# Shared expert: one routed batch instead of two ahead of the first gate product, two signals for the loads, and the sort two units later

### Which function is being tuned?

```python
def _L0_ffn_ref(hidden_states, gate_w, shared_gate_w, ...):
    x = hidden_states.reshape(-1, h)
    shared_out = _swiglu(x, shared_gate_w, shared_up_w, shared_down_w)   # silu(x@gw) * (x@uw) @ dw
    logits = x @ gate_w
    topk_ids = jnp.argmax(logits, axis=-1)
    topk_val = jnp.max(logits, axis=-1)
    scores = jax.nn.sigmoid(topk_val)[:, None]
    xs = x * scores
    order = jnp.argsort(topk_ids)
    sorted_x = xs[order]
    ...
```

### What was edited?

The identity and the router's weights have a semaphore of their own, and the transposes of batch 0 wait for that one alone; TensorE waits for the three weights of the shared expert just ahead of unit 0. Only batch 0 is routed before unit 0; all other batches are routed one batch later than before, so the last is routed in units 28 and 29 and the sort begins at unit 30 instead of 28. The logits of batch 0 are computed between its two expert transposes.

```diff
-    SORT = 7 * NI
+    SORT = 7 * NI + 2
     SCALE = SORT + 13
     def routes(i):
-        return [b for b in (2 * i + 2, 2 * i + 3) if b < B]
-    x_order = [("R", 0), ("R", 1), ("F", 0)]
+        return [b for b in (2 * i + 1, 2 * i + 2) if b < B]
+    x_order = [("R", 0), ("F", 0)]
...
-        LOADED = 16 * 5
+        LOADED = 16 * 3
...
-            for dst, src in ((ident[:, :], "ident"), (wr[:, :, :], "gate_w"), (wg[:, :, :], "sh_gate"), (wu[:, :, :], "sh_up"),
-                             (wd[:, :, :], "sh_down")):
-                sp.dma_start(dst, A[src]).then_inc(loaded, 16)
+            for dst, src in ((ident[:, :], "ident"), (wr[:, :, :], "gate_w")):
+                sp.dma_start(dst, A[src]).then_inc(first_in, 16)
+            for dst, src in ((wg, "sh_gate"), (wu, "sh_up"), (wd, "sh_down")):
+                sp.dma_start(dst[:, :, :], A[src]).then_inc(loaded, 16)
...
+            pe.wait_ge(first_in, 32)
+            turn("R", 0, 0)
+            turn("R", 0, 1)
+            turn("F", 0, 0)
+            logits(0)
+            turn("F", 0, 1)
             pe.wait_ge(loaded, LOADED)
-            for b in range(2):
-                for c in range(2):
-                    turn("R", b, c)
-                logits(b)
-            for c in range(2):
-                turn("F", 0, c)
             for u in range(UNITS):
...
-            for b in range(3):
+            for b in range(2):
                 norm.stats(nc, dve, H, b)
                 apply(b)
-            for b in range(2):
-                largest(b)
             for u in range(UNITS):
                 i, c = u // NI, u % NI
                 gated(u)
                 if c == 0 and i:
                     add(i - 1)
-                    if routes(i - 1):
-                        largest(2 * i + 1)
-                if c == 2 and routes(i):
-                    largest(2 * i + 2)
-                coming = 2 * i + 3 + c // 2
+                if c % 2 == 0 and 2 * i + c // 2 < B:
+                    largest(2 * i + c // 2)
+                coming = 2 * i + 2 + c // 2
```

More of the change, by code:

```diff
@@ L859, in shared_expert @@
         pD = [m.ps(f"pD{t}", [P, T]) for t in range(TPB)]
-        names = ("loaded", "sort_loaded", "zero_set", "zeroed", "xn_ready", "x_turned", "x_copied", "lg_full", "lg_read", "max_ready",
+        names = ("first_in", "loaded", "sort_loaded", "zero_set", "zeroed", "xn_ready", "x_turned", "x_copied", "lg_full", "lg_read", "max_ready",
                  "index_ready", "top_ready", "gate_full", "silu_done", "up_full", "hT_ready", "down_full", "added",
                  "flag_set", "step", "counted", "count_read", "score_ready", "slot_ready", "scaled")
-        (loaded, sort_loaded, zero_set, zeroed, xn_ready, x_turned, x_copied, lg_full, lg_read, max_ready,
+        (first_in, loaded, sort_loaded, zero_set, zeroed, xn_ready, x_turned, x_copied, lg_full, lg_read, max_ready,
          index_ready, top_ready, gate_full, silu_done, up_full, hT_ready, down_full, added,
```

### Where does the old version spend its time?

How to read it: one execution, slowest core, us unless ns; L and a number is a source line. 1 busy time by engine, 2 the same in 40 slices (tenths; PEclk the granted TensorE clock), 3 DMA queues, 4 the chain that set the end, 5 groups by cost and what they waited for, 6 DMA issues and landing times. The chain is left out here.

```text
span 3796.4 us, 61774 instructions
## 1 busy us (share of the span) xinstructions
PE 3238.6 (85%) x21892; PEld 1888.8 (50%) x21893; DVE 1916.7 (50%) x3767; ACT 1372.3 (36%) x2079; POOL 1096.2 (29%) x1097
## 2 busy tenths in 40 slices
PE   7858999999969999789999765999999998837775
PEld 6524454544436656455666423444444444635554
DVE  2136777777644442111111266787777775553333
ACT  2224555555522214122222260444444444313332
POOL 0057777777510006000000260000000000117773
PEclk9978999999979999899999896899999998558988
DMA  0000000000022004435231120000000000415565
GB/s 18 27 0 1 1 1 1 1 1 1 1 83 71 1 1 160 152 133 182 74 112 46 52 72 22 1 1 1 1 1 1 1 1 1 178 58 175 179 181 161
DMA packets 125164, 204.56 MB, mean 54 GB/s; under 512 B 21016, under 2 KB 101239, under 8 KB 118250
## 3 DMA queue, kind: packets, MB, share of 16 engines
q1 hardware_dynamic: 73705, 114.43, 8.8%
q0 software_dynamic: 23040, 56.40, 4.7%
q10 hardware_dynamic: 28224, 30.95, 2.5%
HBM read 119.60 MB, written 92.84 MB: 56 GB/s over the span
## 5 line engine op out<-in xcount | busy, mean ns | idle before, releaser
L482 ACT ACTIVATE dif_prob<-dif_score 128x2048 f32<-128x2048 f32 (+1 forms) x192 | 306.3, 1595 | 311.2 <-PE dif_score L554 311.2
L442 POOL TENSOR_TENSOR dif_rr<-dif_ss,dif_rms_half_neg 128x16 f32<-128x16 f32 x128 | 386.5, 3020 | 10.0
L1880 ACT ACTIVATE ma_prob<-ma_score 102x2048 f32<-102x2048 f32 x128 | 240.6, 1879 | 356.3 <-PE ma_score L1593 356.3
L363 DVE RECIPROCAL dif_rden<-dif_den 128x512 f32<-128x512 f32 x64 | 214.8, 3356 | 207.1 <-PE dif_den L568 207.0
L722 DVE TENSOR_TENSOR ro_hs<-ro_gs,ro_pU 128x512 f32<-128x512 f32 x96 | 66.1, 688 | 450.4 <-ACT ro_gs L692 450.4
L1732 DVE TENSOR_REDUCE ma_qtok<-ma_score 128x8 f32<-128x1632 f32 x128 | 238.0, 1859 | 89.7 <-PE ma_score L1584 89.6
L450 POOL TENSOR_SCALAR_AFFINE_SELECT dif_prob<-dif_prob 128x512 f32<-128x512 f32 x256 | 183.3, 730 | 244.3 <-ACT dif_prob L482 244.2
L781 POOL TENSOR_TENSOR ma_var<-ma_mv,ma_eps 128x4 f32<-128x4 f32 x16 | 3.2, 200 | 802.8 <-DVE ma_mv L777 802.8
L568 PE MATMUL dif_o<-dif_prob,dif_v 128*32 128x512 f32 (+3 forms) x2048 | 196.8, 456 | 26.9 <-DVE dif_yh L365 21.9
L648 PE MATMUL ro_pG<-t_rows,ro_xT 128*128 x384 | 186.3, 609 | 27.4 <-DMA t_rows<-in_ro_gu_dram 27.4
L554 PE MATMUL dif_score<-dif_turned 16*128 16x512 f32 (+3 forms) x2048 | 196.4, 476 | 10.4 <-ACT dif_prob L482 8.0
(11 more groups left out here) (302 smaller groups left out, 6446.0 us busy)
## 6 DMA issues: line engine op xcount, KB each, us to landing
t_rows<-in_ro_gu_dram SPq DMA_DIRECT2D x32, 1024.0 KB, 5.4
t_rows<-in_ro_down_dram POOLq DMA_DIRECT2D x32, 512.0 KB
scratch_slots_x<-rl_zeros SPq DMA_DIRECT2D x16, 1024.0 KB, 16.5
se_xt<-scratch_slots_x SPq DMA_DIRECT2D x128, 128.0 KB, 2.4
scratch_slots_y<-se_o SPq DMA_DIRECT2D x128, 128.0 KB
scratch_sorted_x<-sh_zeros SPq DMA_DIRECT2D x12, 1024.0 KB
scratch_sorted_y<-t_rows ACTq DMA_DIRECT2D x96, 128.0 KB
t_rows<-scratch_sorted_x ACTq DMA_DIRECT2D x92, 128.0 KB, 2.1
```

The source lines that it names most:

```text
L363: nc.vector.reciprocal(rden[:, :], den[:, :]).then_inc(rden_ready, 1)
L442: nc.gpsimd.tensor_tensor(rr[:, c], ss[:, c], half_neg[:, :], ALU.pow).then_inc(rms_ready, 1)
L482: nc.scalar.activation(prob[:, s, :, 0:WIDTH[s]], score[:, :, 0:WIDTH[s]], ACT.Exp, scale=HD ** 0.5).then_inc(exp_done, 1)
L1880: nc.scalar.activation(prob[0:HALF_KEEP, kc, :, :], score[0:HALF_KEEP, :, :], ACT.Exp, scale=HD ** -0.5).then_inc(exp_done, 1)
```

### What were the times without the change?

| what | value |
|---|---|
| median of 3 runs | 3813.13 us (3804.73 to 3818.19) |
| the profiled execution | 3797.93 us, span 3796.4 us |
| TensorE busy over the span | 3238.6 us (85%) |
| VectorE busy over the span | 1916.7 us (50%) |
| TensorE busy, 1115 to 1143 us | 14.27 us of 28, granted clock 0.52 |
| TensorE busy, 1143 to 1340 us | 196.21 us of 197, granted clock 0.99 |
| TensorE busy, 1340 to 1400 us | 52.98 us of 60, granted clock 0.94 |

### What happened to the run time?

The edit hardly moved the run time (-0.37%).

The changed kernel takes 3795.59 us (median of 19 runs, 3790.62 to 3810.25) against 3810.7 us of the kernel before in as many runs. The ratio is 0.9963 with a 95% interval of 0.9951 to 0.9976, which is 9 to 19 us, or 14 us at its middle.

A forecast was written before the change was run, and what follows sets the result against it. TensorE was taken to bound the block, busy for 196.21 of 197 us. The start's gain of about 9 us and the sort's 2 to 3 us made about 12 us, giving 3800.5 us, range 3789 to 3810 us.

The forecast's parts named there:

- The start: Block's start: first gate product near 1130.4 instead of 1142.20 us, 11.8 us earlier; moved routing costs about 2.6 us.
- The clock: Block's start: rising about 4.4 us after the first gate product begins, gain about 9 us; low as long as before, about 5.
- The sort: TensorE's waits of 4.28 and 3.04 us each lose about 2 us, small new waits appear: 2 to 3 us gained.
- The other side: Sort: moved additions stall TensorE four times by 3 us, each with 1.7 us of low clock, 19 against 9: 3823 us.
- The end: End of the block: the scatter ends some microseconds later, still ahead of the block's last product.

The follow-up runs named there:

- separate signal alone: Kernel before, with only a separate signal for identity and router weights; two batches still routed ahead, sort from unit 28: 3810.67 us, ratio 0.9994.
- later sort alone: Kernel before, with only the sort begun two units later, from unit 30; one signal for five loads, two batches routed ahead: 3803.97 us, ratio 0.9977.
- changed, all loads first: Changed kernel, but TensorE waits for all five loads before its first transpose: 3798.97 us, ratio to the kernel before 0.9967.
- changed, sort against the additions: Changed kernel with the sort two more units later, from unit 32, its steps against VectorE's additions: 3806.81 us, ratio to the kernel before 0.9986.

### Why was the prediction right?

The main cause of the measured gain is TensorE's shorter way to its first gate product at the block's start, and the second cause is a sort that no longer makes it wait as long behind VectorE's additions. The start is worth 9.9 of the block's 15.9 us and the sort 6.0 us. The table counts each kernel from the block's first instruction, in us:

| kernel | first transpose | first gate product | second gate product | from there to the block's end | block |
|---|---|---|---|---|---|
| before | 9.19 | 26.96 | 33.60 | 394.19 | 427.79 |
| separate signal alone | 5.14 | 22.97 | 29.88 | 394.34 | 424.22 |
| later sort alone | 8.06 | 25.82 | 33.03 | 386.44 | 419.47 |
| changed, all loads first | 7.71 | 17.31 | 23.66 | 391.20 | 414.86 |
| changed, sort against the additions | 5.14 | 14.84 | 20.71 | 396.30 | 417.01 |
| changed | 5.14 | 14.83 | 20.71 | 391.21 | 411.92 |

*The start, forecast at 11.8 us to the first gate product and about 9 us net.* It was 12.1 us, and 12.9 us to the second gate product. The routing of one batch that moved into units 28 and 29 costs 3.0 us there, against a forecast of 2.6 us: from gate product to gate product the two units take 6.04 and 7.71 us after the change, and 5.16 and 5.60 us with the later sort alone, where they route nothing. That leaves 9.9 us. The table splits it: the signal alone brings 3.6 us of the block (2.9 us by the run that takes it away again), the shorter prologue the rest, 6 to 7 us net of the 3.0 us. No run has the shorter prologue alone; its share is this difference. The larger part is thus not the load but the routed batch: two groups of transposes, one of logits and their waits, 7.1 us, all at the low clock. The stretch from the first transpose to the first gate product shrank by 8.1 us; the last 1 us or so goes with the new order, which puts the logits of batch 0 between its expert transposes where TensorE waited for a copy before, and no run tried that by itself.

*The clock, left open in the forecast between a rise behind the first gate product (about 9 us) and a rise as long after the first transpose as before (about 5 us).* It rose behind the gate product. From the first gate product to the first up product it took 4.4 us before and 3.7 us after, while the low clock ahead of the gate product lasted 17.8 us before and 9.7 us after. In the stretch of 17.8 us TensorE was busy for 13.47 us with transposes and products of 32 columns, at 0.50 all the while. The Trainium skill, "TensorE: Matmul & The Clock Gate", Part 1, says that "the default state is throttled, and activity releases the throttle", and the trace agrees for the gate products: in the changed kernel the granted clock is 0.50 up to 1126.0 us, behind the start of the first one at 1123.92 us, and 1.00 from 1127.2 us. The page also says of the warm-up that the hardware "doesn't count instructions" and that it is a matter of time. These runs show no fixed time from TensorE's first instruction: from the first transpose to the up product of unit 0 it took 22.2 us before and 13.4 us after the change, with the clock at 0.50 up to the gate product in both, and for the same 17.8 us with the signal alone. The measurement decides.

*The sort, forecast at 2 to 3 us, "or more if the clock then doesn't fall".* The 2 to 3 us were too small; what was only added as a possibility came true. The rest of the block is 3.0 us shorter although 3.0 us of routing moved into it, so the sort brought 6.0 us. The waits did what was forecast: 4.28 and 3.04 us became 1.88 and 1.11 us, with new ones of 0.39 and 0.72 us (forecast 0.6 and 0.9 us), 3.2 us less in sum. The other 2.8 us or so goes with the clock: behind the old waits the first product took 3.13 us, at a granted clock of 0.60 and 0.57, behind the new, shorter ones 1.88 us, at 1.00. With the sort moved on by two more units, so that the additions stood ahead of the marks again, waits of 2.74 and 3.04 us came back, with slow products of 2.73 and 3.32 us, and the block took 5.1 us more. What counts is not that the sort is later but what stands ahead of its steps on VectorE.

The forecast named only the additions in front of the two waits and took about 2 us off each; 2.4 and 1.9 us went. For the first wait, four traces separate what stands ahead of the marks (`sh_hot`, which expert each token goes to) on VectorE: TensorE waits 4.28 us with the additions and the largest logits of batch 15 there (before), 2.74 us with the additions alone (sort against the additions), 1.88 us with the logits alone (changed) and 0.34 us with neither (later sort alone); about 0.2 us of the 2.74 and of the 0.34 us is the count's own product, missing from those two traces. The change took away the additions and kept the logits.

*The other side, stalls of 3 us at the additions' new places*, did not come: TensorE waits there for 0.39 and 0.72 us. At the first of these places the additions (1.42 us from 1345.98 us) and the copy of the sums behind them (0.68 us) run beside a gate product that begins at 1345.78 us and takes 1.88 us, and only what is left over is waited for; the marks, which stood behind the additions before, take 2.29 us.

*The end.* The scatter and the loads behind it were expected to end ahead of the block's last product; they do, by over 20 us at their issue (1494.03 against 1517.8 us).

The block's 15.9 us and the 14 us (9 to 19) of the timed kernels agree. The sum of the forecast was 12 us, too low mostly by the sort. The measured time lies 5 us under the forecast of 3800.5 us, inside its range. The forecast gave a chance of 0.54 to a gain of over 0.3%; the gain is 0.37%, with an interval of 0.24 to 0.49%, so on which side of that line it fell was close.

### What carries over to other kernels?

Work that merely fills a pipeline ahead of time is dear at the start of a block, where TensorE's clock is low and each small step waits for a copy; here one batch's routing, with its waits, made most of the 8.1 us by which the stretch ahead of the first gate product shrank (17.8 to 9.7 us), and cost 3.0 us inside the steady loop. Split a semaphore that covers loads of unequal urgency, but look first at what ends the wait: with the loads out of the way it was the normalized rows, so only 3 to 4 us were to be had. And when serial work of one engine is tied to units of another's loop, look at what else that engine does in the same units: a shift by two units, one line, by itself took 7.75 us off the block behind its start.

### What did the runs show of the hardware that was not expected?

A stage whose code is the same in all kernels varied more between profiled runs than the change is worth. The sparse attention, from its first step of the normalization to the start of its last group of scores, in the kernel before, the kernel after and the kernel with all loads first (columns as above; one row of each):

```profile
2281.80:3251.30 969.50, 859.18 (x7704) 425.03 (x7704) 695.66 (x1029) 404.31 (x479) 19.33 (x33) 0.91 0.01 3
```

```profile
2262.80:3245.60 982.80, 871.34 (x7704) 429.69 (x7704) 695.62 (x1029) 404.98 (x479) 19.33 (x33) 0.90 0.01 3
```

```profile
2268.50:3261.80 993.30, 884.08 (x7700) 436.02 (x7704) 695.40 (x1029) 404.87 (x479) 19.31 (x33) 0.88 0.01 3
```

The longer ones go with a lower granted clock (0.91, 0.90, 0.88) and more busy time of TensorE, while VectorE's stays at 695 us; what sets the clock in that stage was not tried. The 13.3 us between the first two rows hide most of the block's 15.9 us in the profiled spans, and it is why one span against another proves nothing at this size. Nor does the last of the five loads land at a fixed time: it released TensorE 9.19, 8.06 and 7.71 us after the block's start in the three kernels that wait for it. After the block's end the same wait of TensorE, 3.18 to 3.19 us, was followed by four transposes of 0.63 us in two kernels (changed, later sort alone) and of 1.08 to 1.09 us in three (before, separate signal alone, changed with all loads first).
